# Transposed probabilities of a non-local block, taken two key blocks at a time

**Trace summary.** How to read it: one execution, slowest core, us unless ns; L and a number is a source line. 1 busy time by engine, 2 the same in 40 slices (tenths; PEclk the granted TensorE clock), 3 DMA queues, 4 the chain that set the end, 5 groups by cost and what they waited for, 6 DMA issues and landing times.

```text
span 1493.1 us, 30818 instructions
## 1 busy us (share of the span) xinstructions
PE 1399.3 (94%) x8496; PEld 1348.8 (90%) x8496; DVE 1170.4 (78%) x3439; ACT 993.6 (67%) x2888; POOL 712.2 (48%) x1123
## 2 busy tenths in 40 slices
PE   7899998999989999899998999989999899999997
PEld 7899988999879998799987999889999899998997
DVE  5877896778867788777886778867788777888885
ACT  3666765667656776566765667667676666667775
POOL 3455454554535546355463544635446354563333
PEclk9999999999999999999999999999999999999999
DMA  3242223222232223322322223222232222322322
GB/s 94 67 115 64 70 69 110 75 65 73 73 102 75 65 77 83 88 75 67 85 79 83 75 70 87 79 77 77 72 86 75 77 79 76 80 75 66 94 56 62
DMA packets 78196, 116.44 MB, mean 78 GB/s; under 512 B 15264, under 2 KB 53408, under 8 KB 77984
## 3 DMA queue, kind: packets, MB, share of 16 engines
q1 hardware_dynamic: 63968, 94.69, 24.4%
q10 hardware_dynamic: 14016, 19.34, 3.7%
HBM read 38.47 MB, written 18.87 MB: 38 GB/s over the span
## 4 chain that ended last, share of the span: by engine, by line
PE 55%; DVE 31%; issue 11%; SPq 1%; DMA 1%; DVEq 1%; ACT 0%; POOL 0%; ACTq 0%
DVE prob L688 11%; DVE quads L719 10%; PE ps_t L506 8%; PE ps_s L389 8%; PE ps_s L387 7%; PE ps_s L388 7%; PE ps_y L387 6%; PE ps_y L389 6%; PE ps_y L388 6%; DVE pt_lo L710 6%; PE ps_s L395 4%; DVE y_lo L701 2%; DVE phi_hi L678 1%; PE ps_o L438 1%; SPq L259 1%
## 5 line engine op out<-in xcount | busy, mean ns | idle before, releaser
L359 POOL TENSOR_TENSOR pt_lo<-prob,pt_hi 128x128 fp32r<-128x128 f32 x864 | 398.5, 466 | 610.2 <-ACT pt_hi L640 610.1
L688 DVE TENSOR_SCALAR_CACHE_REDUCE prob<-ps_s 128x384 f32<-128x384 f32 x864 | 457.8, 549 | 200.1 <-PE ps_s L389 156.5
L635 ACT ACTIVATE pt_hi<-ps_t 128x256 fp32r<-128x256 f32 x864 | 331.9, 384 | 384.3 <-PE ps_t L506 382.8
L574 ACT ACTIVATE prob<-prob,neg_max 128x768 f32<-128x768 f32 x432 | 404.1, 935 | 52.2 <-DVE neg_max L693 52.2
L710 DVE TENSOR_TENSOR pt_lo<-ps_t,pt_hi 128x256 fp32r<-128x256 f32 x864 | 356.2, 416 | 43.4 <-ACT pt_hi L635 43.0
L506 PE MATMUL ps_t<-ident,prob 128*128 128x128 f32 x1728 | 346.6, 282 | 38.1 <-DVE pt_lo L710 37.8
L506 PEld LDWEIGHTS ps_t<-ident,prob 128*128 128x128 f32 x1728 | 317.8, 199 | 58.8 <-DVE pt_lo L710 56.8
L387 PE MATMUL ps_y<-pt_hi,g_hi 128*128 128x384 f32 x864 | 365.9, 423 | 2.5 <-ACT y_t L580 2.1
L387 PE MATMUL ps_s<-phi_hi,th_hi 128*128 128x384 f32 x864 | 306.0, 354 | 16.5 <-issue 13.4
L389 PE MATMUL ps_s<-phi_hi,th_lo 128*128 128x384 f32 x864 | 296.5, 343 | 12.7 <-issue 12.7
L388 PE MATMUL ps_s<-phi_lo,th_hi 128*128 128x384 f32 x864 | 293.9, 340 | 0.0
(11 more groups left out here) (88 smaller groups left out, 1447.8 us busy)
## 6 DMA issues: line engine op xcount, KB each, us to landing
prob<-quads SPq DMA_DIRECT2D x768, 72.0 KB, 2.0
xc<-x SPq DMA_DIRECT2D x48, 384.0 KB, 3.4
res<-x SPq DMA_DIRECT2D x48, 384.0 KB, 3.3
out<-res ACTq DMA_DIRECT2D x47, 384.0 KB, 2.7
out<-res ACTq DMA_DIRECT2D x2, 192.0 KB, 1.9
b_row<-b ACTq DMA_DIRECT2D x1, 192.0 KB, 7.5
w<-w1t ACTq DMA_DIRECT2D x1, 128.0 KB, 4.3
wf<-w2t SPq DMA_DIRECT2D x1, 128.0 KB, 4.1
```

What stands on the lines that cost most here:

```text
L359: nc.gpsimd.tensor_tensor(pt0(pt_lo, slot), turned_block(s, key), pt0(pt_hi, slot).bitcast(F32), ALU.subtract).then_inc(lo0_ready, 1)
L574: nc.scalar.activation(prob[:, s % 2, q, cols], prob[:, s % 2, q, cols], ACT.Exp, bias=neg_max[:, s % 2, q:q + 1], accum_out=part_sum[:, s ...
L635: nc.scalar.activation(pt_hi[:, slot, MID:COLS], ps_t[:, t % SLOTS, 0:COLS - MID], ACT.Copy).then_inc(hi_ready, 1)
L688: nc.vector.tensor_scalar(prob[:, s % 2, q, part * UNIT:(part + 1) * UNIT], ps_s[:, u % SLOTS, 0:UNIT], 1.0, None, ALU.mult, ALU.max, accu ...
```

**Starting point.**

- time, median of 3 runs: 1495.41 us (1493.88 to 1497.21)
- span of the profiled execution: 1493.1 us
- TensorE matmul busy: 1399.3 us, 94%
- VectorE busy: 1170.4 us, 78%
- ScalarE busy: 993.6 us, 67%
- GpSimd busy: 712.2 us, 48%
- rounding of row blocks 1 and 2 (ScalarE, L635): 864 of 384 ns
- rounding of row block 0 (ScalarE, L640): 864 of 307 ns
- rest of row block 0 (GpSimd, L359): 864 of 466 ns

**Task.**

```python
x_theta = conv1x1(x, w1, b1).reshape(B, -1, C_MID)   # C_MID = 128
x_phi = conv1x1(x, w2, b2).reshape(B, C_MID, -1)
x_g = conv1x1(x, w3, b3).reshape(B, -1, C_MID)
att = softmax(einsum('bnc,bcm->bnm', x_theta, x_phi), axis=-1)
y = einsum('bnm,bmc->bnc', att, x_g).reshape(B, C_MID, H, W)
return x + conv1x1(y, w4, b4)
```

**Change tried.** Two key blocks form a pair. At each even tick, and now behind the weighing, four transposes fill one bank (512 columns) of `ps_t`. ScalarE rounds the whole bank at the even tick and row block 0 of both key blocks at the odd tick; VectorE and GpSimd take the rest of a pair at the odd tick. The ring has two slots of two key blocks, and the distance of three ticks stays. TensorE waits for the rests before it weighs, not before it transposes, and GpSimd gets a wait before it splits g. The diff, cut to its core:

```diff
@@ -45,7 +45,9 @@
     PART = PIX // PARTS
     STEP_UNITS = GROUP * UNITS
     SLOTS = 3
-    RING = 4
+    PAIR = 2
+    PAIRS = BLOCKS // PAIR
+    RING = 2
     XS = 3
     RES = 3
     LAG = 3
...
@@ -219,16 +221,16 @@
             i = FIRST_PROJ.index((c, part)) % FIRST_BANKS
             return (ps_t[:, 0, :], ps_t[:, 1, :], ps_o, ps_y, ps_t[:, 2, :])[i][:, 0:COLS]
 
-        def turned_block(s, t):
-
-            return prob[:, s % 2, 0, :].rearrange("p (r t a) -> p r t a", r=QUADS, t=BLOCKS)[:, :, t, :]
-
-        def block0_keys(t):
-
-            return ((), (0, 1))[t] if t < 2 else (t,)
+        def turned_pair(s, k):
+
+            return prob[:, s % 2, 0, :].rearrange("p (r t a) -> p t r a", r=QUADS, t=BLOCKS)[:, PAIR * k:PAIR * (k + 1), :, :]
+
+        def ring(s, pair):
+
+            return (PAIRS * s + pair) % RING
 
         def pt0(tensor, slot):
-            return tensor[:, slot, 0:MID].rearrange("p (r a) -> p r a", r=QUADS)
+            return tensor[:, slot, :, 0:MID].rearrange("p j (r a) -> p j r a", r=QUADS)
 
         def has_next(s, last):
             return not (last and s == STEPS - 1)
@@ -353,10 +355,11 @@
                 g_step = STEPS * n + s
                 proj = proj_chunks(s, last)
                 for t in range(BLOCKS):
-                    for key in block0_keys(t):
-                        slot = (BLOCKS * s + key) % RING
-                        pool.wait_ge(hi0_ready, BLOCKS * g_step + key + 1)
-                        nc.gpsimd.tensor_tensor(pt0(pt_lo, slot), turned_block(s, key), pt0(pt_hi, slot).bitcast(F32),
+                    if t % PAIR == 1:
+                        pair = t // PAIR
+                        slot = ring(s, pair)
+                        pool.wait_ge(hi0_ready, PAIRS * g_step + pair + 1)
+                        nc.gpsimd.tensor_tensor(pt0(pt_lo, slot), turned_pair(s, pair), pt0(pt_hi, slot).bitcast(F32),
                                                 ALU.subtract).then_inc(lo0_ready, 1)
                     for i, (c, at) in enumerate(proj):
                         if t == X_AT[0] + 4 * i:
@@ -373,8 +376,10 @@
                     if s == STEPS - 1 and not last and t in G_AT:
                         if t == G_AT[0]:
                             pool.wait_ge(g_staged, STEPS * (n + 2))
+                        pool.wait_ge(turned, PAIRS * g_step + t // PAIR + 1)
                         split_g(n + 1, G_AT.index(t))
                     if s == 0 and not first and t + BLOCKS in G_AT:
+                        pool.wait_ge(turned, PAIRS * g_step + t // PAIR + 1)
                         split_g(n, G_AT.index(t + BLOCKS))
 
             run(pool, step)
...
@@ -497,28 +502,31 @@
 
                             pe.wait_ge(scores_copied, STEP_UNITS * (g_step + 1) + u - SLOTS + 1)
                             score_unit(nn, ns, u)
-                    if not (first and t < LAG):
-
-                        pe.wait_ge(lo_ready, BLOCKS * g_step + t - LAG + 1)
-                    for q in range(1, GROUP):
-                        if t == 0:
-                            pe.wait_ge(probs_ready, PARTS * (GROUP * g_step + q + 1))
-                        last_mm = nc.tensor.transpose(ps_t[:, t % SLOTS, (q - 1) * MID:q * MID],
-                                                      prob[:, s % 2, q, t::BLOCKS], ident[:, :])
-                    last_mm.then_inc(turned, 1)
-                    if not (first and t < LAG):
-                        pe.wait_ge(lo0_ready, BLOCKS * g_step + t - LAG + 1)
                     if t >= LAG:
                         key = t - LAG
+                        pe.wait_ge(lo_ready, PAIRS * g_step + key // PAIR + 1)
+                        pe.wait_ge(lo0_ready, PAIRS * g_step + key // PAIR + 1)
                         if key == 0 and not first:
                             pe.wait_ge(yt_copied, g_step)
                         if s == 0 and key % GPART == 0:
                             pe.wait_ge(g_ready, GPARTS * n + key // GPART + 1)
-                        weigh(s, key, (BLOCKS * s + key) % RING)
+                        weigh(s, key, ring(s, key // PAIR))
                     elif not first:
-                        mm = weigh((s - 1) % STEPS, BLOCKS - LAG + t, (BLOCKS * s + t - LAG) % RING)
+                        key = BLOCKS - LAG + t
+                        pe.wait_ge(lo_ready, PAIRS * (g_step - 1) + key // PAIR + 1)
+                        pe.wait_ge(lo0_ready, PAIRS * (g_step - 1) + key // PAIR + 1)
+                        mm = weigh((s - 1) % STEPS, key, ring((s - 1) % STEPS, key // PAIR))
                         if t == LAG - 1:
                             mm.then_inc(attended, 1)
+                    if t % PAIR == 0:
+                        for q in range(1, GROUP):
+                            if t == 0:
+                                pe.wait_ge(probs_ready, PARTS * (GROUP * g_step + q + 1))
+                            for j in range(PAIR):
+                                at = (j * (GROUP - 1) + q - 1) * MID
+                                last_mm = nc.tensor.transpose(ps_t[:, t // PAIR % SLOTS, at:at + MID],
+                                                              prob[:, s % 2, q, t + j::BLOCKS], ident[:, :])
+                        last_mm.then_inc(turned, 1)
                     if t == T_TURN and first:
                         pe.wait_ge(theta_summed, STEPS)
                     if t == T_TURN and not first:
...
@@ -630,14 +638,15 @@
                     if t == T_YT and not first:
                         copy_y(g_step)
 
-                    act.wait_ge(turned, BLOCKS * g_step + t + 1)
-                    slot = (BLOCKS * s + t) % RING
-                    nc.scalar.activation(pt_hi[:, slot, MID:COLS], ps_t[:, t % SLOTS, 0:COLS - MID],
-                                         ACT.Copy).then_inc(hi_ready, 1)
-                    if t == 1:
-                        act.wait_ge(block_moved, 16 * QUADS * QUADS * (g_step + 1))
-                    for key in block0_keys(t):
-                        nc.scalar.activation(pt0(pt_hi, (BLOCKS * s + key) % RING), turned_block(s, key),
+                    if t % PAIR == 0:
+                        act.wait_ge(turned, PAIRS * g_step + t // PAIR + 1)
+                        nc.scalar.activation(pt_hi[:, ring(s, t // PAIR), :, MID:COLS],
+                                             ps_t[:, t // PAIR % SLOTS, :].rearrange("p (j c) -> p j c", j=PAIR),
+                                             ACT.Copy).then_inc(hi_ready, 1)
+                    else:
+                        if t == 1:
+                            act.wait_ge(block_moved, 16 * QUADS * QUADS * (g_step + 1))
+                        nc.scalar.activation(pt0(pt_hi, ring(s, t // PAIR)), turned_pair(s, t // PAIR),
                                              ACT.Copy).then_inc(hi0_ready, 1)
                     if t == T_HI and not first:
                         round_y(g_step, s - 1)
@@ -702,13 +711,14 @@
                                                    scalar=inv_sum[:, s % 2, q:q + 1], in1=y_hi[:, cols].bitcast(F32),
                                                    op0=ALU.mult, op1=ALU.subtract).then_inc(y_ready, 1)
 
-            def rest_of_probs(steps_before, s, t):
-
-
-                slot = (BLOCKS * s + t) % RING
-                dve.wait_ge(hi_ready, BLOCKS * steps_before + t + 1)
-                nc.vector.tensor_tensor(pt_lo[:, slot, MID:COLS], ps_t[:, t % SLOTS, 0:COLS - MID],
-                                        pt_hi[:, slot, MID:COLS].bitcast(F32), ALU.subtract).then_inc(lo_ready, 1)
+            def rest_of_probs(steps_before, s, pair):
+
+
+                slot = ring(s, pair)
+                dve.wait_ge(hi_ready, PAIRS * steps_before + pair + 1)
+                nc.vector.tensor_tensor(pt_lo[:, slot, :, MID:COLS],
+                                        ps_t[:, pair % SLOTS, :].rearrange("p (j c) -> p j c", j=PAIR),
+                                        pt_hi[:, slot, :, MID:COLS].bitcast(F32), ALU.subtract).then_inc(lo_ready, 1)
 
             def turn_quarter(steps_before, s, b):
 
...
@@ -775,8 +785,8 @@
                                                 ).then_inc(sums_ready, 1)
                         dve.wait_ge(sums_ready, g_step + 1)
                         nc.vector.reciprocal(inv_sum[:, s % 2, :], row_sum[:, :]).then_inc(inv_ready, 1)
-                    if not (first and t == 0):
-                        rest_of_probs(g_step, s, t - 1)
+                    if t % PAIR == 1:
+                        rest_of_probs(g_step, s, t // PAIR)
                     if t in QUAD_AT and has_next(s, last):
                         if t == min(QUAD_AT):
                             dve.wait_ge(block_moved, 16 * QUADS * QUADS * (g_step + 1))
...
```

(19 more changed lines are left out.)

**After the run.** Run time went up by 0.95%.

The kernel takes 1510.11 us (median, 1508.28 to 1511.05) against 1495.11 us before it on the same chip: ratio 1.0095, 95% interval 1.0081 to 1.0109. It is slower by 0.95%, about 14 us (the two medians lie 15.0 us apart), where 1485 us was forecast. The profiled execution has a span of 1506.5 us.

A forecast was written before the change was run, and what follows sets the result against it. It took TensorE to bound most of each step, VectorE late in a step. Terms 11 + 9 + 8 - 9 - 13 gave about 6 us saved; with some losses hidden behind VectorE, it forecast 1485 us, range 1462 to 1507 us.

The forecast's parts named there:

- TensorE's row of transposes: On TensorE, four transposes in a row with one slow start save 0.045 us for each of 432 pairs, 11 us on path.
- the copy: On ScalarE, rounding after four transposes stands ahead of the copy of y: about 0.2 us in 47 steps, 9 us lost.
- the rounding of row block 0: On ScalarE, last third of a step, it stands behind a 935 ns exponential: 0.4 us in some 32 steps, 13 us lost.
- the hidden losses: Some of the losses hide behind VectorE; no separate size given beside the sum of about 6 us saved.
- VectorE's stretch gets 9 us shorter: VectorE's 864 subtractions become half as many, twice the size: 0.07 us saved a pair, 30 us in all, 9 on path.
- 8 us of the waits ahead of the transposes go: On TensorE, a pair's second block has its rest one tick earlier, removing 8 us of the 37.8 us of waits.
- The strongest way to the other side: In 16 steps without projections two pairs each wait over 1 us for exponential and rounding, half that elsewhere: 1512 us.

**Why the prediction was wrong.**

The forecast was 1485 us, a small gain; the kernel took 1510.11 us against 1495.11 us, 0.95% slower. The main cause is the order of work on ScalarE, which the pairs made harmful in two places of about equal size. The pair's row block 0 is rounded one tick late, behind a whole exponential, so GpSimd's rest for key block 14 is the last to come and TensorE stops for 0.77 us in 16 steps and 0.40 us in 8, 15.5 us in all: with that rounding moved ahead of the exponential the kernel took 1486.57 us, as the stop went and 9 us more came back at the program's six jumps from one image to the next. And the copy of y stands behind a rounding that waits for four transposes, so the first weighing of each of 47 steps comes 0.34 us late, 16 us: with the copy alone moved ahead it took 1494.28 us. With both moved it took 1465.52 us. These 31.5 us, and 5 us of a slower row of transposes on TensorE, outweigh the about 22 us that the pairs gain.

The forecast named both of these losses. What it had wrong most is TensorE's row of transposes: of the 25 us between forecast and measured time this term makes up 16 us, the copy 7 us, the rounding of row block 0 some 3 us and the hidden losses 4 us, less 5 us for a gain that came out larger. Step by step:

- *TensorE saves 0.045 us a pair, 19 us, 11 us of them on the path.* Wrong, and of the wrong sign. Four transposes take 0.386 us up to the next matmul, not 0.35 us, so four and one slow start take 471 ns and two pairs 460 ns: 5 us lost. The step read the cost of a further transpose off a row of three of another tensor (0.24 against 0.15 us, some 0.09 to 0.10 us); each further one costs 108 to 120 ns. Its own numbers would have given 2 x 0.15 + 0.085 - 0.35 = 0.035 us a pair, not 0.045. And the slow start was no fixed cost to be shared: with it a transpose comes to 115 ns in a pair (230 / 2) and 118 ns in a row of four (471 / 4). The Trainium skill, "TensorE: Matmul & The Clock Gate", section "LDWEIGHTS (loading the stationary operand)", puts a weight load at columns / 1.2 in ns, for 128 columns an estimate of 107 ns. The trace agrees in the distance between the loads of a row, 108 to 120 ns from the second load on, up to the load of the matmul behind them, though the record of one load lasts 192 to 231 ns. Each transpose has a load of its own, 1728 for 1728; that the load, and not the transpose's own pass, sets this distance is not shown by a run.
- *VectorE's stretch gets 9 us shorter, and 8 us of the waits ahead of the transposes go.* Right in kind, too small in size. The subtraction of two key blocks takes 686 ns against 2 x 416, 0.146 us less a pair where 0.07 us was assumed, and TensorE's waits for VectorE's rest fell from 37.8 us to 21.6 us. As the remainder of 14 = 16 + 15.5 + 5 - gain the gain is about 22 us, against 17 us in the forecast. The kernel with both moves bears this out: 22 - 5 us, and 13 us that its six jumps took less than in the kernel before, are 30 us; it was 32 us faster.
- *The copy of y costs 0.2 us in each of 47 steps, 9 us.* The mechanism was right; the term was mis-sized. It measured 0.34 us, and 16 us came back when the copy alone was moved.
- *Row block 0 behind an exponential costs 0.4 us in some 32 steps, 13 us.* The mechanism was right. The stop is 0.77 us in the 16 steps without projections, 0.40 us in 8 with one chunk, and none in the others: 15.5 us.
- *Some of the losses hide behind VectorE.* Wrong. Moving the copy shortened even the steps with two chunks of projections, by 0.35 us each.
- *The strongest way to the other side: in the steps without projections pairs wait out an exponential, 1512 us.* This came within 2 us of the time, but by one stop a step instead of two, and with half of the loss from the copy; that the number is so near is in part luck.

That VectorE's longer subtraction, or the transposes' place behind the weighing, set the late weighing of key block 14 is ruled out: the stop went while both stayed, and the waits for VectorE's rest remained at 21.5 us.

**What to carry to other kernels.**

When work is merged into larger pieces, look up what stands between two pieces on each in-order engine: an instruction whose inputs are ready should not stand behind one that waits or takes long. Here two such moves turned a 0.95% loss into a 2.15% gain with the same instructions. Price a row of short transposes by the start-to-start time within a row, with the late start of the matmul behind it counted in, and count a wait that modelled ends hide by the gap between starts.

**What the runs showed of the hardware that was not expected.**

Removing a stop of TensorE just ahead of the program's jump gave back more than the stop. With row block 0 rounded early in the last step before the jump alone, the stop of 0.77 us went and the stretch across the jump also fell from 7.69 to 5.75 us, in six jumps 12 us. Of the 1.94 us a jump, 1.2 us are a shorter standstill: from the last matmul ahead of the jump to the first behind it 4.97 us passed in the changed kernel and 3.76 us with the move, on average. The granted clock goes the same way: around the six jumps it stood at 0.50 of full speed (1.2 GHz) for 38 us in the changed kernel and for 17 us with the move. At one of the six jumps with the move it stayed at 1.00 (2.4 GHz), after 5 us in which TensorE was busy for 1.62 us; at the same jump of the changed kernel it was 0.50 for the 5 us that followed 5 us with 0.41 us busy.

Why the standstill is shorter stays open. The stop is not needed for a long stretch: the kernel before, which has no stop at key block 14, took 7.78 us, with TensorE standing still twice for 2.2 to 2.9 us. The profile names nothing that TensorE waited for there, and no run here separates the stop from the new order on ScalarE and GpSimd.
